# Causal attention with value-product strips of tiles 0,1,6,7 and 2-5, one key block per step, and scores moved behind the fills

### Which function is being tuned?

```python
scores = jnp.einsum('bqhd,bkhd->bhqk', q, k) / jnp.sqrt(jnp.float32(DK))
causal = jnp.tril(jnp.ones((S, S), dtype=bool))
scores = jnp.where(causal, scores, jnp.float32(-1000000000.0))
p = jax.nn.softmax(scores, axis=-1)
o = jnp.einsum('bhqk,bkhd->bqhd', p, v).reshape(B, S, D_MODEL)
return o @ wo.T
```

### What does the change do?

The strips of a head become tiles 0,1,6,7 and tiles 2-5. For each key block the product covers the tiles from b on, in one or two runs; b = 0 of the first strip is one matmul over two separate pieces. Each step now takes one key block (b = 1 to 5 in steps 0 to 4, then 6 and 7 in step 5). The scores come after the fills and before the value product, and granules 2 and 3 are both filled in step 6, granule 4 in step 7. The next phase reads each half of the tokens in two pieces per chunk.

```diff
--- before.py
+++ after.py
@@ -1304,6 +1304,21 @@
 SHIFT_ROWS = 2
 
 
+def strip_runs(tiles, b):
+
+    if b == 0:
+        return [(tiles[0], len(tiles), 0)]
+    runs = []
+    for at, tile in enumerate(tiles):
+        if tile < b:
+            continue
+        if runs and runs[-1][0] + runs[-1][1] == tile:
+            runs[-1] = (runs[-1][0], runs[-1][1] + 1, runs[-1][2])
+        else:
+            runs.append((tile, 1, at))
+    return runs
+
+
 def causal_phase(nc, q_parts, k_parts, v_heads, weighted_t, units, ident_dram):
 
     PAIRS = units // 2
@@ -1315,6 +1330,10 @@
     last_block = [max(b for b in range(TILES) if offsets[b] < (g + 1) * BANK) for g in range(GRANULES)]
     diagonals = [[b for b in range(TILES) if g * BANK <= offsets[b] < (g + 1) * BANK] for g in range(GRANULES)]
     done_with = [(offsets[b + 1] - 1) // BANK for b in range(TILES)]
+    PAIR_WIDTH = 2 * P
+    STRIP_TILES = ((0, 1, 6, 7), (2, 3, 4, 5))
+    LAST_TILE = [tiles[-1] for tiles in STRIP_TILES]
+    STRIP_RUNS = [[strip_runs(tiles, b) for b in range(TILES)] for tiles in STRIP_TILES]
     RING = 3
     RING_ITEMS = 2 * GRANULES + 1
     TURN = 2
@@ -1566,22 +1585,26 @@
                         pe.wait_ge(v_loaded[side], (it + n // 2) * 32 + 32)
                         pe.wait_ge(moved.sem, moved.after(it, move_place(n - 1)))
                     pe.wait_ge(taken.sem, taken.after(it, ring_place(n, done_with[b], 1)))
-                    for j in range(2):
-                        for half in range(HALVES):
-                            first = max(b * P, half * BANK)
-                            if first >= (half + 1) * BANK:
-                                continue
-                            strip = STRIP * (2 * j + half)
-                            at = offsets[b] + first - b * P
-                            mm = nc.tensor.matmul(ps_out[strip:strip + STRIP, first - half * BANK:BANK], values[side][:, j, b, :],
-                                                  weights[:, j, at:at + (half + 1) * BANK - first], start=(b == 0), stop=(b == (half + 1) * QUAD - 1))
+                    for run in range(2):
+                        for j in range(2):
+                            for s, runs in enumerate(STRIP_RUNS):
+                                if run >= len(runs[b]):
+                                    continue
+                                first, count, slot_at = runs[b][run]
+                                strip = STRIP * (2 * j + s)
+                                to = ps_out[strip:strip + STRIP, slot_at * P:(slot_at + count) * P]
+                                last = b == LAST_TILE[s]
+                                if b == 0 and s == 0:
+                                    row = weights[:, j, 0:SEQ].rearrange("p (f t) -> p f t", t=PAIR_WIDTH)
+                                    mm = nc.tensor.matmul(ps_out[strip:strip + STRIP, :].rearrange("p (f t) -> p f t", t=PAIR_WIDTH), values[side][:, j, b, :],
+                                                          row[:, 0:4:3, :], start=True, stop=last)
+                                else:
+                                    at = offsets[b] + (first - b) * P
+                                    mm = nc.tensor.matmul(to, values[side][:, j, b, :], weights[:, j, at:at + count * P], start=(b == 0), stop=last)
                     mm.then_inc(weighed.sem, 1)
 
                 def slot(it, n, scoring, tail, head):
                     for k in range(TILES):
-                        if scoring:
-                            score(it, n, 2 * k)
-                            score(it, n, 2 * k + 1)
                         if k < 4:
                             if tail:
                                 fill(it, n - 2, LATE + k)
@@ -1593,12 +1616,15 @@
                                 else:
                                     pass_over(pe, made, it, turn_place(n - 1))
                         else:
-                            for g in (k - 4,) if k < 7 else (3, 4):
+                            for g in {4: (0,), 5: (1,), 6: (2, 3), 7: (4,)}[k]:
                                 if head:
                                     fill(it, n - 1, g)
                                 else:
                                     pass_over(pe, made, it, ring_place(n - 1, g, 0), 2)
-                        for b in {0: (1,), 2: (2,), 3: (3,), 4: (4,), 5: (5, 6, 7)}.get(k, ()):
+                        if scoring:
+                            score(it, n, 2 * k)
+                            score(it, n, 2 * k + 1)
+                        for b in {0: (1,), 1: (2,), 2: (3,), 3: (4,), 4: (5,), 5: (6, 7)}.get(k, ()):
                             if tail:
                                 weigh(it, n - 2, b)
                             else:
@@ -1861,15 +1887,19 @@
                 def load(b, n, early):
                     side = n % 2
                     by_batch = out_t.rearrange("(b c h) s r t -> b c s h r t", b=BATCH, c=CHUNKS)
-                    heads_at, sums_at = [[by_batch[bass.ds(b + n // 2, 1), c, side, :, rows:rows + HEAD_DIM, :].rearrange("b h r t -> (b h) r t")
-                                          for c in range(CHUNKS)] for rows in (0, HEAD_DIM)]
+                    width = BANK // 2
+
+                    def strip_at(c, part, rows):
+                        strip = part if side == 0 else 1 - part
+                        return by_batch[bass.ds(b + n // 2, 1), c, strip, :, rows:rows + HEAD_DIM, side * width:(side + 1) * width].rearrange("b h r t -> (b h) r t")
                     u_at, x_at = tokens(u_mid, b, n), tokens(x_mid, b, n)
                     if not early:
 
                         sp.wait_ge(y_made.sem, y_made.after(b, (n - 2) * PAIRS + PAIRS - 1))
                     for c in range(CHUNKS):
-                        sp.dma_start(sums[side][:, c, :], sums_at[c]).then_inc(heads_loaded[side], 16)
-                        sp.dma_start(heads[side][:, c, :], heads_at[c]).then_inc(heads_loaded[side], 16)
+                        for part in range(2):
+                            sp.dma_start(sums[side][:, c, part * width:(part + 1) * width], strip_at(c, part, HEAD_DIM)).then_inc(heads_loaded[side], 16)
+                            sp.dma_start(heads[side][:, c, part * width:(part + 1) * width], strip_at(c, part, 0)).then_inc(heads_loaded[side], 16)
                     if not early:
                         sp.wait_ge(y_added.sem, y_added.after(b, (n - 2) * PAIRS + PAIRS - 1))
                     sp.dma_start(u_in[side][:, :, :], u_at).then_inc(u_loaded[side], 16)
@@ -2102,7 +2132,7 @@
 
                 def norm_heads(b, n):
                     side = n % 2
-                    dve.wait_ge(heads_loaded[side], (b + n // 2) * 64 + 64)
+                    dve.wait_ge(heads_loaded[side], (b + n // 2) * 128 + 128)
                     nc.vector.reciprocal(inverse[:, :, :].rearrange("p c t -> p (c t)"), sums[side][:, :, :].rearrange("p c t -> p (c t)")).then_inc(sums_inverted.sem, 1)
                     dve.wait_ge(sums_inverted.sem, sums_inverted.after(b, n))
                     nc.vector.tensor_tensor(heads[side][:, :, :], heads[side][:, :, :], inverse[:, :, :], ALU.mult).then_inc(heads_ready.sem, 1)
```

### What did one profiled run look like?

One profiled execution on the slowest core, in us unless ns is written; L12 is line 12 of the kernel. 1 busy time (PEld: TensorE's weight loads), 2 busy tenths in 40 slices (PEclk: granted clock), 3 DMA queues, 4 the chain that ended last, 5 costly groups with the idle time before them and its releaser, 6 DMA issues. The chain is left out here.

```text
span 5139.0 us, 86937 instructions
## 1 busy us (share of the span) xinstructions
PE 4527.8 (88%) x25280; PEld 2589.0 (50%) x25280; DVE 2757.1 (54%) x5552; ACT 2429.0 (47%) x3873; POOL 2041.5 (40%) x1276
## 2 busy tenths in 40 slices
PE   7747999999999999487799999999699999999799
PEld 3324555555555555354333333333456566655587
DVE  8757777777777777454444544544333343333100
ACT  2226898888889888222244444444222222222000
POOL 6539999999999999221000000000100000000021
PEclk9878999999999999798677777777799999999655
DMA  4542222222222212376323333332310111100352
GB/s 138 173 154 73 76 68 76 65 72 68 78 74 64 69 41 66 99 221 186 86 77 83 87 82 81 85 84 74 89 38 29 32 38 35 38 25 14 98 134 57
DMA packets 438967, 413.97 MB, mean 81 GB/s; under 512 B 236979, under 2 KB 343629, under 8 KB 435818
## 3 DMA queue, kind: packets, MB, share of 16 engines
q1 hardware_dynamic: 432202, 396.63, 27.2%
q0 software_dynamic: 6688, 16.41, 1.3%
HBM read 276.51 MB, written 136.05 MB: 80 GB/s over the span
## 5 line engine op out<-in xcount | busy, mean ns | idle before, releaser
L335 DVE CUSTOM_DVE_ANT_0 first_negated<-first_ps_scores,first_masks 128x1024 f32<-128x1024 f32 x768 | 934.7, 1222 | 379.0 <-PE first_ps_scores L248 223.3
L387 ACT ACTIVATE first_probs<-first_negated,first_row_min 128x1024 f32<-128x1024 f32 x768 | 905.5, 1179 | 155.2 <-DVE first_row_min L335 155.1
L260 PE MATMUL first_ps_probs_t<-first_ident,first_probs 128*128 128x128 f32 x6144 | 827.2, 278 | 109.8 <-ACT first_probs L387 57.6
L1626 DVE CUSTOM_DVE_ANT_0 pd_negated<-pd_ps_scores,pd_masks 128x128 f32<-128x128 f32 (+7 forms) x768 | 559.1, 756 | 603.1 <-PE pd_ps_scores L1526 597.9
L260 PEld LDWEIGHTS first_ps_probs_t<-first_ident,first_probs 128*128 128x128 f32 x6144 | 695.8, 142 | 363.0 <-issue 198.0
L898 POOL TENSOR_TENSOR lepe_total<-lepe_total,lepe_product 96x1024 f32<-96x1024 f32 x360 | 865.8, 2405 | 2.2
L1646 ACT ACTIVATE pd_weights<-pd_ps_ring 128x512 f32<-128x512 f32 x864 | 469.0, 594 | 623.2 <-PE pd_ps_ring L1551 621.0
L888 POOL TENSOR_TENSOR lepe_product<-lepe_image,lepe_weights 96x1024 f32<-96x1024 f32 x360 | 698.9, 1943 | 25.9
L396 ACT COPY first_probs_t<-first_ps_probs_t 128x512 f32<-128x512 f32 x1152 | 644.6, 598 | 100.4 <-PE first_ps_probs_t L260 100.3
L248 PE MATMUL first_ps_scores<-first_keys,first_queries 96*128 96x512 bf16 x1536 | 465.3, 384 | 65.5 <-DMA first_keys<-split_k 60.6
L1498 POOL CAST pd_shift<-pd_row_min 128x16 fp32r<-128x16 f32 x48 | 9.4, 196 | 1129.5 <-PE pd_ps_ring L1551 620.0
(11 more groups left out here) (188 smaller groups left out, 5514.8 us busy)
## 6 DMA issues: line engine op xcount, KB each, us to landing
first_masks<-mask SPq DMA_DIRECT2D x96, 512.0 KB, 7.7
pf_w_in<-w_gate_up SPq DMA_DIRECT2D x32, 696.0 KB
split_k<-pa_parts SPq DMA_DIRECT2D x96, 192.0 KB
first_queries<-split_q SPq DMA_DIRECT2D x96, 192.0 KB, 2.6
first_keys<-split_k SPq DMA_DIRECT2D x96, 192.0 KB, 2.7
q_parts<-pc_parts SPq DMA_DIRECT2D x16, 768.0 KB
k_parts<-pc_parts SPq DMA_DIRECT2D x16, 768.0 KB
pd_k_one<-k_parts SPq DMA_DIRECT2D x96, 128.0 KB
```

The lines of the kernel that those rows point to most:

```text
L260: tr = nc.tensor.transpose(ps_probs_t[:, h % RING, (b - first) * P:(b - first + 1) * P], probs[:, i % 2, b * P:(b + 1) * P], ident[:, :])
L335: nc.vector.tensor_tensor_reduce(negated[:, i % 2, 0:wide], ps_scores[:, i % 2, 0:wide], added, -1.0, 3.0e38, ALU.add, ALU.min, row_min[:, ...
L387: nc.scalar.activation(probs[:, i % 2, 0:wide], negated[:, i % 2, 0:wide], ACT.Exp, bias=row_min[:, i % items:i % items + 1], scale=-1.0). ...
L1626: nc.vector.tensor_tensor_reduce(negated[:, i % 2, 0:wide], ps_scores[:, i % 2, 0:wide], masks[:, SEQ - wide:], -1.0, 3.0e38, ALU.add, ALU ...
```

### What were the times without the change?

| what | us |
|---|---|
| median of three runs | 5162.3 |
| the three runs | 5163.04, 5162.3, 5161.09 |
| the profiled execution | 5140.9 |
| its span in the trace | 5139.0 |
| TensorE busy in the span | 4527.8 (88%) |
| value product (L1576), 2304 instructions | 446.0 busy |
| value products of b = 5, 6, 7 together, at full clock | 1.49 |
| step from one score to the next with a wait for VectorE (3036.62 to 3038.66) | 2.04 |
| VectorE's reduction of 1024 columns / of 128 columns (causal phase) | 1.225 / 0.289 |
| issue of one load of weighted sums in the next phase (SyncE) | 0.71 to 5.93 |

### Did it help?

Change in run time: +1.7%.

The changed kernel takes 5239.62 us (median of four runs, 5235.84 to 5263.16) against 5162.67 us before: a ratio of 1.0172, 95% interval 1.0152 to 1.0192. The matrix work did become smaller, but TensorE does most of it at half clock. The profiled executions show a larger gap, 5139.0 to 5234.1 us of span, since the profiled one of the kernel before (5140.9 us) lies 22 us under its median.

A forecast was written before the change was run, and what follows sets the result against it. The prediction took TensorE, alternating between two clocks, to set the causal phase's pace. Saving 2.0 us per two pairs, 24 times, gives 48 us; less 6 us for loads, 42 us net: 5120 us, between 5045 and 5200.

The forecast's parts named there:

- a product lasts as long as its widest strip: Value product, causal phase: its widest strip sets its time; eight instructions over four strips take 1.06 us, four over two 1.05.
- the new strips so save time at half clock: Causal phase: 512 fewer widest-strip columns are worth 1.7 us a pair at half clock, nearly 1.5 us of it real.
- each of the two clocks keeps its share of the time: TensorE in the causal phase: two pairs take 47.8 us, one mostly at each clock; 5120 us holds if these shares stay.
- a gain of 48 us in the phase: Causal phase: two pairs save 2.0 us, 0.5 us of it left at full clock; 24 times that makes 48 us.
- The 26.5 us assumed for a pair at half clock: Causal phase, slower case: every pair at half clock takes about 26.5 us, so the phase grows by 48 times 2.6 us.
- the time could end on the other side because less full clock is granted: Causal phase: waits closer together, some in the half-clock stretch, mean less full clock; about 5285 us; slower given 0.18.
- the transposition of the maxima would wait: TensorE, causal phase: the transposition follows the last scores sooner, so it waits for the maxima; no separate size given.
- the doubled loads of the next phase cost 6 us: Next phase: twice as many loads, at 0.71 us and more each, some ahead of its first work; 6 us subtracted.

### Why was the prediction wrong?

The main cause: taking 512 columns per pair of heads off the value product's widest strips cost TensorE much of its full clock in the causal phase. Its mean granted clock there fell from 0.74 to 0.57 (share of time at 2.4 GHz from 0.49 to 0.14), the phase grew by 96 us, and the kernel went from 5163 to 5240 us. Streaming the cut columns again, with zero weights, through the changed kernel brought the clock to 0.71 to 0.73 and the time to 5157.5 us; leaving 512 columns out of the kernel before, with nothing else of the change, took the clock to 0.57 to 0.61 and the time to 5284 us.

- That a product lasts as long as its widest strip, and that the new strips so save time at half clock: right where the runs show it. The product of key block 4 went from 1.92 to 1.08 us at half clock and that of key block 3 from 1.93 to 1.51 us, while those of key blocks 1 and 2 kept their length, 1.93 to 1.94 us.
- That each of the two clocks keeps its share of the time: this is the step that failed. It carried the whole sum, a gain of 48 us in the phase, and was taken over from the kernel before without a reason. The share at full clock fell from 0.49 to 0.14 instead, and the phase lost 96 us. The 26.5 us assumed for a pair at half clock was the work alone: the trace has 27.98 us, of which 1.44 us are two waits of TensorE, 0.77 us for ScalarE and 0.67 us for VectorE.
- That the time could end on the other side because less full clock is granted, at 5285 us: the right symptom, but the cause named for it was TensorE's waits lying closer together in the new order of the steps, so what nearness there is to the measured 5240 us is luck: it took every pair at half clock, without the waits in it. The new order with the old strips kept the clock at 0.71 to 0.76 in its profile and cost 1.0% (5197.5 us); the new strips in the old order, where the waits stayed in their places among the work, took it to 0.55 and cost 3.5% (5340 us). The kernel before waits more than the changed one, 79.4 against 61.5 us from 2500 to 3580 us. With the changed kernel's work rearranged so that 23.3 us of waiting were left in that stretch, the clock was still 0.55 to 0.60 and the time 5273 us.
- That the transposition of the maxima would wait: no such wait shows among the changed kernel's. In the new order with the old strips, which had more of the full clock, it waited seven times from 2500 to 3580 us, 5.9 us in all.
- That the doubled loads of the next phase cost 6 us: about half of that. From the last copy of finished strips to the end it took 1512.4 to 1513.3 us in the three profiles with the old loads and 1515.9 to 1517.1 us in the five with the new ones, 3 to 4 us more.

Waits probably play a part in how long the full clock lasts. With the new strips in the old order it came for three or four microseconds and went at the two waits that followed, one for VectorE and one for ScalarE. The kernel before passed through the same two waits at full clock and lost it at the next ones, 24 us after it rose. What stays open is how the order and the strips act together: the new order cost 21 us of the phase with the old strips and gained 82 us with the new ones (1292.8 to 1210.9 us). In the old order the columns streamed again brought back only three quarters of the loss (1292.8 to 1159.7 us, against 1114.7 before the change), so something else in the new strips costs time there. Why fewer columns lose the clock was not isolated either. The kernel before changed clocks about every 24 us, which is also the length of a pair (23.7 us), and fewer columns also move the waits against this beat; no run moved one without the other.

The Trainium skill, page "TensorE: Matmul & The Clock Gate", section on the HAM clock gate (Part 1), says of the clock that "the default state is throttled, and activity releases the throttle". The runs agree in direction: putting streams back raised the clock from 0.57 to 0.71 and more. The same page of the Trainium skill, in its section on HAM oscillation, traces a falling clock in another kernel to waits for DMA between groups of matmuls, and names as remedies a loop order without these waits or padding. Here the falls also come at waits, of 0.6 to 0.8 us, for ScalarE and VectorE; with most of the waiting gone the clock stayed at 0.55 to 0.60, and adding columns raised it. Whether both kernels lose the clock in the same way, no run here shows.

### What carries over to other kernels?

Where TensorE alternates between its two clocks, price a cut in matrix work at both, and do not assume that the shares of the clocks stay: the work taken out may be what brings the full clock. Test that before tuning by streaming the removed columns again as zero-weighted products; if the kernel gets faster by doing more, as here by 82 us, the lost clock costs more than the columns save. Read the granted clock by stage beside the busy share: 95% busy at 0.55 is slower than 93% at 0.74.

### What was not expected of the hardware?

- Leaving out work made the kernel 2.3% slower (5162.85 to 5284.2 us), and adding work to the changed kernel made it faster (5239.6 to 5157.5 us).
- In the changed kernel TensorE stayed at half clock for some 120 us at a time with two waits of 0.7 to 0.8 us per 28 us as its only breaks.
- Zero-valued weights served to bring the clock back: products whose weights are all zero raised its mean from 0.57 to 0.71 and more.
